# Adding routed results to the output by accumulating scatters

### What is the reference?

```python
    xf = x.reshape(T, dim)
    scores = jax.nn.softmax((xf @ gate_w).astype(jnp.float32), axis=-1)
    _, sel = jax.lax.top_k(scores + expert_bias[None, :], TOPK)
    ...
    routed_in = xf[token_idx] * top_scores_sorted[:, None]
    h = jax.nn.silu(jax.lax.ragged_dot(routed_in, w1, counts)) * jax.lax.ragged_dot(routed_in, w3, counts)
    routed_out = jax.lax.ragged_dot(h, w2, counts)
    out = jax.nn.silu(xf @ sw1) * (xf @ sw3) @ sw2
    out = out.at[token_idx].add(routed_out)
    ...
    x = x + jnp.tanh(g_ffn[1]) * _L1_ffn_ref(_layernorm(x, axis=-1), ...)
    return x
```

### Which lines change?

The shared result, still in `x`, is stored to the output as one transfer once all 8 tiles are added. VectorE scales each routed tile by the layer's gate as it drains it, into a ring of 8 buffers (in `rows[0]`). GpSimd then scatters the tile straight to the output with an addition in the DMA; the first such scatter waits for the store, every later one for the one before it. The rows' places in the output are computed on VectorE at the end of the dispatch; unused slots get a place past the end, which is dropped. The pair load, the pair sums and the last additions of the second layer are gone. The first layer is as it was.

```diff
@@ -35,6 +35,7 @@
 MOST = NT // 2 + ((PAIRS - E) // P + E + 1) // 2 - 1
 AHEAD = 6
 RING = 4
+ADDS = 8
 ROUTED = 2 * (MOST + 1) - NT
 SLOTS = ROUTED * P
 TILES = NT + ROUTED
@@ -101,6 +102,7 @@
         self.shared_in, self.routed_in, self.rows_stored = own("shared_in"), own("routed_in"), own("rows_stored")
         self.gathered = [own(f"gathered{i}") for i in range(AHEAD)]
         self.y_loaded = [own(f"y_loaded{i}") for i in range(NT // 2)]
+        self.adds = n == 1
         self.scattered = [own(f"scattered{i}") for i in range(RING)]
 
         self.normed = own("normed")
@@ -158,6 +160,7 @@
         logitsT = sU[0][:, 0:2 * P]
         hT = [carve(HP).rearrange("p (c t) -> p c t", c=3) for _ in range(2)]
         yrow = [carve(D) for _ in range(RING)]
+        yadd = [rows[0][:, i * D:(i + 1) * D] for i in range(ADDS)]
         pairs = tmp[:, :].rearrange("p (i k d) -> p i k d", i=NT, k=TOPK)
 
         probs = [tmp[:, i * NT * D:(i + 1) * NT * D].rearrange("p (h t s) -> p h t s", h=QUADS, t=2)
@@ -206,6 +209,7 @@
         more_pairs = sb("more_pairs", [P, 1], I32)
         slot_sum, slot_gate = sb("slot_sum", [P, ROUTED]), sb("slot_gate", [P, ROUTED])
         goes_to, comes_from = sb("goes_to", [P, ROUTED], I32), sb("comes_from", [P, ROUTED], I32)
+        adds_to = coef[:, :, :, :].rearrange("p i k n -> p (i k n)").bitcast(I32)[:, 0:ROUTED]
         negmax = [sb(f"negmax{i}", [P, QUADS, 2]) for i in range(2)]
         expsum = [sb(f"expsum{i}", [P, QUADS, 2]) for i in range(2)]
         expinv = [sb(f"expinv{i}", [P, 2, QUADS]) for i in range(2)]
@@ -238,7 +242,7 @@
             sem(n) for n in ("pv_psum", "inverted", "spread_psum", "weight_ready", "attn_ready", "attn_added"))
         var_ready, sqrt_ready, rstd_ready, xn_ready = (
             sem(n) for n in ("var_ready", "sqrt_ready", "rstd_ready", "xn_ready"))
-        x_final, out_stored = sem("x_final"), sem("out_stored")
+        out_stored, out_added, places_ready = sem("out_stored"), sem("out_added"), sem("places_ready")
         pairs_summed = sem("pairs_summed")
 
         L = [Layer(0, A["h0"], sem, W0, xnd[0], yd[0], tg[:, 2:3], False, 0, 3,
@@ -316,12 +320,13 @@
                                  ).then_inc(l.y_loaded[j], 16)
 
             load_pairs(l0, last_of(sp, l0))
-            load_pairs(l1, last_of(sp, l1))
-            for i in range(NT):
-                sp.wait_ge(x_final, i + 1)
-                sp.dma_start(A["out"].rearrange("b (f p) d -> p (b f) d", p=P)[:, i], x[:, i, :]
-                             ).then_inc(out_stored, 16)
-            sp.wait_ge(out_stored, 16 * NT)
+            sp.wait_ge(l1.shared_added, NT)
+            sp.dma_start(A["out"].rearrange("b (f p) d -> p (b f) d", p=P), x[:, :, :]).then_inc(out_stored, 16)
+            sp.wait_ge(out_stored, 16)
+            last = last_of(sp, l1)
+            for q in range(FEWEST, MOST + 1):
+                with sp.If(last == q):
+                    sp.wait_ge(out_added, (2 * (q + 1) - NT) * 16)
 
 
         @block.gpsimd
@@ -394,8 +399,19 @@
 
                 j = t - NT
                 pool.wait_ge(l.y_ready, j + 1)
-                g.indirect_dma_start(out=l.yd, out_offset=bass.IndirectOffsetOnAxis(ap=goes_to[:, j:j + 1], axis=0),
-                                     in_=yrow[t % RING], in_offset=None).then_inc(l.scattered[t % RING], 16)
+                if l.adds:
+                    if j == 0:
+                        pool.wait_ge(places_ready, 1)
+                        pool.wait_ge(out_stored, 16)
+                    else:
+                        pool.wait_ge(out_added, j * 16)
+                    g.indirect_dma_start(out=A["out"].rearrange("b s d -> (b s) d"),
+                                         out_offset=bass.IndirectOffsetOnAxis(ap=adds_to[:, j:j + 1], axis=0),
+                                         in_=yadd[j % ADDS], in_offset=None, bounds_check=B * S - 1, oob_is_err=False,
+                                         compute_op=ALU.add).then_inc(out_added, 16)
+                else:
+                    g.indirect_dma_start(out=l.yd, out_offset=bass.IndirectOffsetOnAxis(ap=goes_to[:, j:j + 1], axis=0),
+                                         in_=yrow[j % RING], in_offset=None).then_inc(l.scattered[j % RING], 16)
 
             def dispatch(l):
 
@@ -467,7 +483,6 @@
 
             dispatch(L[1])
             routed(L[1])
-            sum_pairs(L[1])
 
 
         @block.scalar
@@ -1270,6 +1285,14 @@
                 do(v.tensor_scalar(comes_from[:, :], goes_to[:, :], float(PAIRS - 1), None, ALU.min))
                 v.tensor_scalar(comes_from[:, :], comes_from[:, :], 1, None, ALU.logical_shift_right
                                 ).then_inc(l.slots_ready, 1)
+                if l.adds:
+                    dve.wait_ge(l.slots_ready, 1)
+                    mark(v.tensor_scalar(ints[:, 0:ROUTED], comes_from[:, :], NT - 1, P.bit_length() - 1,
+                                         ALU.bitwise_and, ALU.logical_shift_left))
+                    mark(v.tensor_scalar(ints[:, ROUTED:2 * ROUTED], comes_from[:, :], 3, None, ALU.logical_shift_right))
+                    do(v.tensor_scalar(eid_f[:, :], goes_to[:, :], float(PAIRS - 1), float(B * S), ALU.is_gt, ALU.mult))
+                    do(tt(ints[:, 0:ROUTED], ints[:, 0:ROUTED], ints[:, ROUTED:2 * ROUTED], ALU.add))
+                    tt(adds_to[:, :], ints[:, 0:ROUTED], eid_f[:, :], ALU.add).then_inc(places_ready, 1)
 
             def mixture(l):
                 H = l.hidden
@@ -1299,6 +1322,12 @@
 
                 def drain_y(t):
                     dve.wait_ge(l.y_psum, t + 1)
+                    if l.adds:
+                        if t == NT:
+                            dve.wait_ge(l.rows_stored, 32)
+                        at_least(dve, out_added, (t - NT - ADDS + 1) * 16)
+                        v.tensor_scalar(yadd[(t - NT) % ADDS], y_bank(t), l.tg, None, ALU.mult).then_inc(l.y_ready, 1)
+                        return
                     at_least(dve, l.scattered[t % RING], (t - NT) // RING * 16)
                     scale = 1.0 if l.gated_input else slot_gate[:, t - NT:t - NT + 1]
                     v.tensor_scalar(yrow[t % RING], y_bank(t), scale, None, ALU.mult).then_inc(l.y_ready, 1)
@@ -1453,19 +1482,6 @@
                 statistics(i)
 
             mixture(L[1])
-            def last_tile(k):
-
-                return v.scalar_tensor_tensor(x[:, NT - 1, :], pairs[:, NT - 1, k, :], L[1].tg, x[:, NT - 1, :],
-                                              ALU.mult, ALU.add)
-
-            for i in range(NT - 2):
-                receive(L[1], i).then_inc(x_final, 1)
-            dve.wait_ge(L[1].y_loaded[(NT - 1) // 2], 16)
-            mark(last_tile(0))
-            receive(L[1], NT - 2).then_inc(x_final, 1)
-            settle()
-            last_tile(1).then_inc(x_final, 1)
-
 
 # ---- launch: the host only lays the arrays out ----
 def _pack(w1, w3, w2):
```

### Where does the old version spend its time?

One profiled execution on the slowest core, in us unless ns is written; L12 is line 12 of the kernel. 1 busy time (PEld: TensorE's weight loads), 2 busy tenths in 40 slices (PEclk: granted clock), 3 DMA queues, 4 the chain that ended last, 5 costly groups with the idle time before them and its releaser, 6 DMA issues.

```text
span 365.6 us, 5516 instructions
## 1 busy us (share of the span) xinstructions
PE 279.8 (77%) x1541; PEld 201.3 (55%) x1541; DVE 205.3 (56%) x546; ACT 126.0 (34%) x347; POOL 113.1 (31%) x148
## 2 busy tenths in 40 slices
PE   0105669999999999999277599997689599999700
PEld 0004456676777777776165377775546466666400
DVE  2999748932333333335299977756668533444433
ACT  2552644122211212122065477774642132322100
POOL 3000610061054444523342224200101437674532
PEclk9999689999999999999779999999999999999955
DMA  6999970021022121110610000000110122232173
GB/s 225 430 425 419 425 325 0 0 74 30 0 59 69 61 71 60 60 44 31 185 76 1 0 3 2 0 0 3 73 44 0 35 69 83 92 100 74 60 257 104
DMA packets 9695, 37.19 MB, mean 102 GB/s; under 512 B 2752, under 2 KB 3776, under 8 KB 8384
## 3 DMA queue, kind: packets, MB, share of 16 engines
q1 hardware_dynamic: 4464, 24.70, 17.1%
q0 software_dynamic: 4224, 12.06, 10.0%
q10 hardware_dynamic: 976, 0.02, 0.1%
HBM read 28.66 MB, written 8.13 MB: 101 GB/s over the span
## 4 chain that ended last, share of the span: by engine, by line
PE 43%; DVE 21%; issue 13%; POOL 9%; DMA 7%; ACT 3%; SPq 0%; POOLq 0%; DVEq 0%; ACTq 0%
PE bank L752 16%; PE bank L771 9%; POOL yd L397 5%; PE bank L857 5%; PE bank L871 3%; DMA tmp<-yd 3%; PE bank L760 2%; POOL rows L389 2%; DVE quant L931 2%; DMA x<-in_x 2%; PE bank L885 2%; DVE tmp L931 2%; DVE st L935 2%; DVE x L1353 2%; PE bank L712 2%
## 5 line engine op out<-in xcount | busy, mean ns | idle before, releaser
L752 PE MATMUL bank<-W,tmp 128*128 x232 | 79.7, 479 | 0.0
L771 PE MATMUL bank<-W,tmp 128*128 (+1 forms) x272 | 67.4, 380 | 0.0
L397 POOL DMA_INDIRECT yd<-tmp,goes_to x38 | 37.5, 987 | 70.0 <-DVE tmp L1304 69.7
L1297 DVE COPY tmp<-bank 128x384 f32<-128x384 f32 (+1 forms) x38 | 18.8, 494 | 70.2 <-PE bank L760 70.1
L752 PEld LDWEIGHTS bank<-W,tmp 128*128 128x128 f32 x232 | 41.2, 190 | 18.9 <-issue 6.9
L771 PEld LDWEIGHTS bank<-W,tmp 128*128 128x128 f32 x272 | 47.6, 190 | 4.4
L389 POOL DMA_INDIRECT rows<-xn,comes_from x38 | 36.7, 965 | 38.0 <-DVE comes_from L1271 22.3
L556 ACT ACTIVATE tmp<-bank 128x341 f32<-128x341 f32 (+1 forms) x36 | 15.6, 434 | 67.7 <-PE bank L752 67.6
L602 ACT ACTIVATE tmp<-bank,negmax 128x256 f32<-128x256 f32 x64 | 29.8, 472 | 18.5 <-DVE negmax L1376 18.4
L857 PE MATMUL bank<-ctx_n,W 128*128 (+1 forms) x128 | 33.5, 388 | 1.2 <-ACT tmp L602 1.1
L752 PE MATMUL bank<-W,xT 128*128 128x341 f32 (+1 forms) x96 | 32.7, 479 | 0.0
(11 more groups left out here) (171 smaller groups left out, 367.3 us busy)
## 6 DMA issues: line engine op xcount, KB each, us to landing
W<-in_w SPq DMA_DIRECT2D x4, 2132.0 KB, 22.1
W<-in_w SPq DMA_DIRECT2D x4, 1408.0 KB, 38.6
tmp<-yd SPq DMA_DIRECT2D x8, 512.0 KB, 6.5
xn<-rows POOLq DMA_DIRECT2D x4, 512.0 KB, 3.5
W<-in_w SPq DMA_DIRECT2D x1, 1066.0 KB, 10.5
ctx_t<-in_ctx_t SPq DMA_DIRECT2D x2, 512.0 KB, 5.9
x<-in_x SPq DMA_DIRECT2D x2, 512.0 KB, 8.1
ctx_n<-in_ctx_n SPq DMA_DIRECT2D x1, 1024.0 KB, 30.7
```

Source lines behind the costliest of these rows:

```text
L397: g.indirect_dma_start(out=l.yd, out_offset=bass.IndirectOffsetOnAxis(ap=goes_to[:, j:j + 1], axis=0), in_=yrow[t % RING], in_offset=None) ...
L752: last = mm(ps[bank][:, 0:n], tokens, cols(w, k * l.per_kb + at, n), start=(k == 0), stop=(k == KB - 1))
L771: last = mm(bank, hT[t % 2][:, c, :], cols(w, l.down + c * D, D), start=(c == 0), stop=(c == C - 1))
L1297: v.tensor_copy(hT[t % 2][:, 0:l.chunks, :].rearrange("p c t -> p (c t)"), ps[5][:, 0:l.chunks * P]).then_inc(l.hT_by_dve, 1)
```

### What were the times without the change?

| | |
|---|---|
| median of the runs | 370.21 us |
| profiled execution: its own time | 367.47 us |
| profiled execution: span of the trace | 365.6 us |
| mean granted TensorE clock | 0.949 |
| TensorE busy | 279.8 us (77%) |
| VectorE busy | 205.3 us (56%) |
| ScalarE busy | 126.0 us (34%) |
| GpSimd busy | 113.1 us (31%) |

### Did it help?

Slower: a run takes 7.2% more time than it did.

The changed kernel takes 396.84 us (median of four runs, 394.62 to 398.1) against 370.11 us before (four runs on the same chip). The ratio is 1.0723, 95% interval 1.0664 to 1.0782: slower. The profiled execution took 398.1 us, its span is 396.3 us; it is the slowest of its four runs, and the profiled execution of the kernel before (367.47 us) is faster than any of its four, so the spans differ by 30.7 and the medians by 26.7.

A forecast was written before the change was run, and what follows sets the result against it. The prediction took the serial chain of 18 accumulating scatters to set the end: start 304.0, 17 links of 3.7, last landing 3.4, program end 3.4, span 373.7 against 365.6, 8 us more: 378 us, range 361 to 397.

The forecast's parts named there:

- The mechanism: Second layer's routed stage: 18 accumulating scatters, each issued after the one before landed, set the end; slower, chance 0.61.
- the link of 3.7 us: Chain of accumulating scatters: time per link, 3.4 from issue to landing plus about 0.28 until GpSimd starts the next.
- The landing: Accumulating scatter, issue to landing: taken as 3.4 us, an estimate between 2.5 and 4.5; every 0.1 is worth 1.8 us.
- both of the prediction's bounds: Landing of an accumulating scatter: 2.5 us like a plain scatter, or 2.5 + 2.0 = 4.5 with read and write in sequence.
- The gap: Between links of the chain: GpSimd starts about 0.28 us after the event it waits for.
- The break-even: Chain's cost against the tail gained: the sides were called even at a landing near 3.0 us.
- the way to a gain that the prediction named: DMA engines overlap both reads, an add lands in 2.5, the chain keeps step with TensorE: 362 us; faster had chance 0.36.
- the stated range: Whole kernel's time: 361 to 397 us around the predicted 378.
- the prediction's own sum: Span of the changed kernel: 304.0 + 17 x 3.7 + 3.4 + 3.4 = 373.7 us, against 365.6 before.
- The start: First link of the chain: waits for the whole 1 MB store, about 5 us after 298.68, so near 304.0, not 301.7.
- The read-back, the sums and the stores: Serial tail after the last scatter: taking these and the additions off the path removes about 13 us.

### Why was the prediction wrong?

**The mechanism held, its size did not.** The prediction had the accumulating scatters as a serial chain that sets the end, with TensorE held back behind it, and forecast slower: 378 us, 8 more. Measured were 396.84, 26.7 more. The main cause is that chain: 18 accumulating scatters, each issued only after the one before has landed, at 4.74 us a link. With the additions kept but sent to distinct rows, so that none waits for another, the scatters started every 3.2 us while gathers stood between them, and the kernel took 366.4 us; with the chain kept but the scatters plain and without bounds check it took 371.5. Both kernels leave the routed results out of the output, and the kernel before took 372.5 in the same batch. Neither the additions nor the chain alone made the kernel slower; the two together do.

**The step that failed is the link of 3.7 us**: 3.4 from issue to landing and 0.28 to the next start. Measured on average: 3.87 and 0.87.

- *The landing.* 3.4 was taken between a plain scatter (2.5) and a read and a write one after the other (4.5). The median is 3.8. GpSimd's part grows from 0.99 to 1.58, which both of the prediction's bounds left at its old size, and what lies behind it from about 1.5 to 2.2. The addition makes both: plain scatters with the same bounds check had 1.02 and landed in 2.5, additions without the check had 1.58 and 3.8.
- *The gap.* 0.28 was read from a scatter that itself waits for a drain on VectorE and carried over to the chain. In all chains, plain or adding, with or without the check, 0.7 to 0.9 passed. That is 0.59 a link in the changed kernel, 10 us over 17, and more than the landing's 0.47. It isn't that a landing takes longer to be noticed: without the chain, with GpSimd idle and a VectorE drain as the event, 0.77 passed too. There and in the chains the wait stands on an instruction ahead of the scatter, in the kernel before on the scatter itself. Exchanging the order in which GpSimd waits for the drain and for the landing left both ahead of the scatter (397.5 us). That its place makes the half microsecond fits every row, but no chain with the wait on the scatter was run. As an estimate, 17 x 0.59 = 10 us less would still leave the kernel at 387, slower than before.
- *The break-even.* The prediction had both sides even at a landing near 3.0, and that rested on the gap of 0.28. A chain of plain scatters, which it had level with the tile at 2.8 a link, took 3.28, and 371.5 us beside 372.5 for the kernel before in the same batch. So the way to a gain that the prediction named, an addition landing like a plain scatter, would have brought next to nothing.

That the measured time still lies just inside the stated range is chance. By the prediction's own sum its upper end, 397, stands for a landing of about 4.5, with read and write one after the other; the landing was 3.8, and the gap made up the rest.

**The start.** The first link was put at 304.0 and came at 307.36: the last shared addition 1.7 later, the 1 MB store 6.0 instead of 5, the gap 0.97 instead of 0.28. The first of these isn't shown to be the change's: four matmuls at 292.6 took 3.20 instead of 1.74 at a granted clock of 0.58, mostly the lower of its two levels, where the same stretch of the kernel before had 1.00. Windows from 292 to 296 us, first of the kernel before, then of the changed one (busy us of each engine, then the clock):

```profile
292.00:296.00 4.00, 3.72 (x16) 2.55 (x17) 0.72 (x2) 1.57 (x5) 3.09 (x4) 1.00 0.34 107
```
```profile
292.00:296.00 4.00, 3.69 (x8) 1.95 (x9) 0.00 (x0) 0.51 (x2) 3.09 (x4) 0.58 0.33 104
```

In both, TensorE had stood still twice for about 0.9 us just before, waiting for gathers; of the five variants run afterwards three show 1.00 there and two 0.57.

**The sum redone.** Predicted span 373.7, measured 396.3, 22.6 apart: 3.4 at the start, 17 x (4.74 - 3.7) = 17.7 in the links, about 0.3 in the last landing and 1.3 behind it.

**What held.** The read-back, the sums and the stores did leave the end: after the last scatter's start 8.4 us remain instead of 19.2. That TensorE's stalls are a consequence and not the cause is seen in the last three links, which ran at 4.56 with TensorE done.

Why the chain can't simply be dropped is stated by the Trainium skill ("DMA: Bandwidth & Descriptors", section "Rules for kernel authors"): an accumulating DMA reads its destination and writes it later, and another write to the same bytes in between is lost, so one waits for the earlier one's semaphore. No run here shows such a loss. The same page (section "Anatomy of one DMA — SWDGE (gpsimd) path") puts most of a DMA's fixed time into the confirmation of the write. In the traces 1.5 of a plain scatter's 2.5 us to landing lie behind GpSimd's work; no run here splits that part into moving and confirming.

### What carries over to other kernels?

In these runs a landing of 3.8 us was hidden while the next DMA could be issued (a start every 3.2) and cost its full length when the next one waited for it. So price a chain by start to start: the time from issue to landing and the gap until the waiting engine's next DMA starts, times its length. Read both from rows of the same kind, and for the gap look at which instruction holds the wait: with the wait on the scatter itself it was 0.28, with the wait on an instruction ahead of it 0.7 to 0.9, be the event a drain or a landing. Set the link against the stage's pitch (2.81 here) before counting the tail that it saves. If it is longer, look first for distinct destinations, which let the same additions run at GpSimd's pace; here they would leave each token's two results still to be brought together.

### What did the runs show of the hardware?

- An accumulating indirect scatter of 128 rows of 1 KB occupied GpSimd for 1.58 us and landed 3.8 us after issue; a plain one 0.99 and 2.5. GpSimd's queue counted 3456 DMA packets with the accumulating scatters and 1728 with plain ones in the same stretch, 96 more for each scatter.
- With the bounds check a link was 0.09 to 0.16 us longer (3.37 against 3.28 for plain scatters, 4.74 against 4.58 for adding ones; the runs without it also wrote to another DRAM buffer). 0.10 of it lies in the gap in both pairs (0.87 against 0.77 and 0.76), where the register move stands.
- Without waits between them, the additions started every 3.2 us with a gather between and every 1.9 without, and still landed in 3.8, so their landings overlap the next one's issue.
- From the event to the start of the scatter 0.28 us passed where the scatter itself held the wait (the kernel before) and 0.7 to 0.9 where an instruction ahead of it did: behind a landing in every chain tried, and 0.77 behind a VectorE drain in the kernel without the chain.
